# A gated cross-attention block: in one quad of four, the fp16 exponentials as a VectorE copy of the fp32 ones

## Chip, cores and metric

One core of one Trainium2 chip. The metric is the device time of one execution in microseconds (us). "Before" is the kernel as it stands, "after" the kernel with the change.

## What is computed

A Flamingo-like stack of four layers over x of 32 batches x 128 positions x 128 channels. Every layer is a gated attention and a gated feed-forward part. Cut to what matters:

```python
for l in range(4):
    x = x + tanh(g_xattn[l]) * xattn[l](layernorm(x), ctx, ctx)
    x = x + tanh(g_ffn[l]) * ffn[l](layernorm(x))
# attentions 0, 1 and 3: 16 heads of 8 channels; 0 is causal with rotary positions, 1 and 3 are unmasked
scores = einsum('bhqd,bhkd->bhqk', qh, kh) * scale        # 128 x 128 for each batch and head
probs = softmax(scores)
ctx = einsum('bhqk,bhkd->bhqd', probs, vh)
# attention 2: 16 heads of 64; it is another function of the kernel
```

## The kernel before

The kernel is written with hand-placed semaphores; its phases (layer norms, four attentions, four feed-forward parts) follow each other with a meeting of all engines between them. Attentions 0, 1 and 3 come from one function, `narrow_attention(l)`. It takes the 32 batches in 8 groups of 4 and the 16 heads of a batch in 4 quads of 4 heads, so that one unit of work is a quad: 128 partitions x 512 elements. There are 128 quads in each attention.

Precision is kept by halves: a value is split into an fp16 high half and an fp16 low half. For the exponentials `Phi` is the high half, `P32` the fp32 value and `Plo` the low half, P32 - Phi. Each tile has one place for each quad, so that quad q of a batch writes over quad q of the batch before.

What is done for a quad, by engine:

- PE (TensorE): `scores` (L969) for the row maxima, and two batches later `scoresT` (L981), the transposed scores with the maxima taken off; then `values` (L996 to L998), three products for each head, with Phi and Plo.
- DVE (VectorE): `row_max` (L1124) of the scores.
- ACT (ScalarE): `exps`, two exponentials of the same PSUM bank, first to Phi (L1049), then to P32 (L1050); the second one raises `exp_done`.
- POOL (GpSimd): `low_half` (L1212), Plo = P32 - Phi. It waits for `exp_done`, and `values` waits for it through `plo_pool`. POOL does nothing else in the unmasked attentions.

Once in a batch DVE also adds the turned maxima (`bring_in_max`, L1131) and normalises (`normalise`, L1137 and L1140), PE turns the output (L1017) and ACT stores it (L1087). Once in a group there are the projections of the next group and the output projection: ACT and then DVE take the halves of k and q (L1060 and L1182) and of v (L1077 and L1186), ACT stores the output projection (L1069) and DVE adds it to x (L1170, L1173).

Each engine has one list written out by hand, and works strictly in its order. It is a loop over groups g, batches k = 0 to 3 in the group, and quads q. At step (k, q) the batches b0, b1, b2, b3 are at different stages: b0 is the newest, b3 is three batches older. The jobs of a group have places of their own:

```python
slots = {(0, 0): ["yt"], (0, 1): ["kp"] + ["kp2"] * rotary, (0, 2): ["yb"], (0, 3): ["qp"] + ["qp2"] * rotary,
         (2, 3): ["v"]}
```

DVE's list at a step, with the place that the change uses (in the kernel before, DVE_QUADS is empty and nothing is done there):

```python
if q == NORM_STEP and ok(b3, B):
    normalise(b3, (k - 3) % 2)
if ok(b0, B):
    row_max(b0, q, k % 2)
bl, quad = (b2, q - 1) if q else (b3, 3)
if quad in DVE_QUADS and ok(bl, B):
    low_half(bl, quad)
for job in slots.get((k, q), []):
    job_run(job, g, gp)
```

So what belongs to quad 3 of batch b stands on DVE right behind the row maximum of quad 0 of batch b + 3. PE's list at a step is: scores of b0, scoresT of b2, the jobs, then the values of quad q + 1 of b3 (at q = 3 of quad 0 of b2).

Of the kernel before, what the change touches and what calls it, by code (L numbers as in the profile page):

```python
# [14 lines left out]
ACT = mybir.ActivationFunctionType  # L15
# [14 lines left out]
def wait(eng, sem, count):  # L30

    if isinstance(count, int) and count <= 0:
        return
    eng.wait_ge(sem, count)
# [91 lines left out]
def body(nc, A, out, B, upto, ctx):  # L126
# [680 lines left out]
    def narrow_attention(l):  # L807
# [3 lines left out]
        scale = float(dh) ** -0.5  # L811
        rotary, masked = l == 0, l == 0
# [14 lines left out]
        P32 = work.take([4, 512], F32)  # L827
        Phi = work.take([4, 512], FP16)
# [10 lines left out]
        if rotary:  # L839
# [3 lines left out]
        names = ["s_ready", "max_done", "mt_ready", "mt_stored", "st_ready", "exp_done", "plo_dve", "plo_pool", "pv_done",  # L843
                 "rec_done", "o_done", "ot_ready", "ot_stored", "yt_ready", "y_stored", "yb_ready", "x_done", "ctx_staged",
                 "ones_set", "kp_ready", "qp_ready", "k32_done", "q32_done", "v_ready", "hi_k", "hi_q", "hi_v", "lo_kq",
                 "lo_v", "zeros_dve", "zeros_pool", "k_const", "k_wrote", "q_wrote", "k_spread", "q_spread", "turn_done"]
        s = {n: phase_sem("att", n) for n in names}
        w_loaded, w_count = att_loaded[l], att_loads(l)[1]

# [4 lines left out]
        YT = 3  # L854
        OT_STEP, TURN_STEP, BRING_STEP, NORM_STEP = 1, 1, 2, 3
        POOL_QUADS = (0, 1, 2, 3)
        DVE_QUADS = tuple(q for q in range(4) if q not in POOL_QUADS)

        order = []
# [10 lines left out]
        def ok(index, n):  # L870

            return not isinstance(index, int) or 0 <= index < n
# [170 lines left out]
        def scalar(act):  # L1043
            def exps(b, quad):
                ps = PS[2 + quad % 2]
                act.wait_ge(s["st_ready"], 4 * b + quad + 1)
                wait(act, s["pv_done"], 4 * b + quad - 3)
                wait(act, *low_done(b - 1, quad))
                act.activation(Phi[:, quad, :], ps[:], ACT.Exp, scale=scale)  # L1049
                act.activation(P32[:, quad, :], ps[:], ACT.Exp, scale=scale).then_inc(s["exp_done"], 1)  # L1050

            def high_of(kind, src, g, ready, count):

                hl, col = (khl, 1) if kind == "k" else (qhl, 0)
                act.wait_ge(s[ready], count)
                wait(act, s[f"{kind}_wrote"], 48 * g)
                if rotary:
                    act.copy(hl[:, 0, :], src).then_inc(s[f"hi_{kind}"], 1)
                else:
                    act.activation(hl[:, 0, :], src, ACT.Identity, bias=cols[:, l, col:col + 1]).then_inc(s[f"hi_{kind}"], 1)  # L1060

            def job_run(job, g, gp):
                ps = PS[banks[job]]
                if job == "yt":
                    a = g - YT
                    if ok(a, NG):
                        act.wait_ge(s["yt_ready"], a + 1)
                        wait(act, s["yb_ready"], a)
                        act.activation(y32, ps[:], ACT.Identity, scale=cols[:, l, 6:7], bias=cols[:, l, 3:4]).then_inc(s["y_stored"], 1)  # L1069
                elif not ok(g, NG):  # L1070
                    return
                elif job in ("kp", "qp") and not rotary:
                    high_of(job[0], ps[:], g, f"{job}_ready", g + 1)
                elif job == "v":
                    act.wait_ge(s["v_ready"], g + 1)
                    wait(act, s["pv_done"], 16 * (g - 1))
                    act.copy(V[gp][:, :, 0, :, 0:dh], ps[:].rearrange("p (b h d) -> p b h d", b=GB, h=H)).then_inc(s["hi_v"], 1)  # L1077

            def iteration(g, gp):
                for k in range(GB):  # L1080
                    b0, b1, b2, b3, b4 = batches(g, k)
                    for q in range(4):
                        if q == OT_STEP and ok(b4, B):
                            act.wait_ge(s["ot_ready"], b4 + 1)
                            if k == 0:
                                wait(act, s["yt_ready"], g - 2)
                            act.activation(oT[:, 128 * k:128 * k + 128], PS[banks[f"ot{k}"]][:, 0:128], ACT.Identity,  # L1087
                                           bias=cols[:, l, 4:5]).then_inc(s["ot_stored"], 1)
                        if ok(b2, B):
                            exps(b2, q)  # L1090
                        for job in slots.get((k, q), []):
                            job_run(job, g, gp)
                        if rotary and ok(g, NG):
                            if (k, q) == (0, 2):
                                high_of("k", k32, g, "k32_done", g + 1)
                            if (k, q) == (1, 0):
                                high_of("q", q32, g, "q32_done", g + 1)
            rounds(act, iteration)
# [14 lines left out]
        def vector(dve):  # L1113
# [29 lines left out]
            def low_half(b, quad):  # L1143
                dve.wait_ge(s["exp_done"], 4 * b + quad + 1)
                wait(dve, s["pv_done"], 4 * b + quad - 3)
                dve.tensor_tensor(Plo[:, quad, :], P32[:, quad, :], Phi[:, quad, :], ALU.subtract).then_inc(s["plo_dve"], 1)

            def turned_heads(kind, g):

                first = PS[banks[kind + "p"]][:].rearrange("p (b t) -> p b t", b=GB)  # L1150
                second = PS[banks[kind + "p2"]][:].rearrange("p (b t) -> p b t", b=GB)
                dst, i = (k32, 0) if kind == "k" else (q32, 1)
                dve.wait_ge(s[f"{kind}p_ready"], 2 * g + 2)
                dve.tensor_tensor(turn1.rearrange("p (b t) -> p b t", b=GB), first,
                                  rope[:, 0:1, :].to_broadcast([128, GB, 128]), ALU.mult).then_inc(s["turn_done"], 1)
                dve.tensor_tensor(turn2.rearrange("p (b t) -> p b t", b=GB), second,
                                  rope[:, 1:2, :].to_broadcast([128, GB, 128]), ALU.mult).then_inc(s["turn_done"], 1)
                dve.wait_ge(s["turn_done"], 4 * g + 2 * i + 2)
                wait(dve, s["lo_kq"], 2 * (g - 1) + i + 1)
                dve.tensor_tensor(dst, turn1, turn2, ALU.add).then_inc(s[f"{kind}32_done"], 1)  # L1160
                dve.wait_ge(s[f"{kind}32_done"], g + 1)
# [27 lines left out]
            def iteration(g, gp):  # L1189
                for k in range(GB):  # L1190
                    b0, b1, b2, b3, b4 = batches(g, k)
                    for q in range(4):
                        if q == BRING_STEP and ok(b1, B):
                            par, kk, bp = place(gp, k, 1)
                            bring_in_max(b1, f"mt{k}", par, slice(128 * kk, 128 * kk + 128), bp)
# [4 lines that stand above are left out]
                        bl, quad = (b2, q - 1) if q else (b3, 3)  # L1200
                        if quad in DVE_QUADS and ok(bl, B):
                            low_half(bl, quad)
                        for job in slots.get((k, q), []):
                            job_run(job, g, gp)
            rounds(dve, iteration)


        def gpsimd(pool):
            def low_half(b, quad):
                pool.wait_ge(s["exp_done"], 4 * b + quad + 1)  # L1210
                wait(pool, s["pv_done"], 4 * b + quad - 3)
                pool.tensor_tensor(Plo[:, quad, :], P32[:, quad, :], Phi[:, quad, :], ALU.subtract).then_inc(s["plo_pool"], 1)  # L1212

            def iteration(g, gp):
                for k in range(GB):
                    b2 = batches(g, k)[2]
                    for q in range(4):
                        if q in POOL_QUADS and ok(b2, B):
                            low_half(b2, q)
                        if rotary and ok(g, NG) and (k, q) in ((0, 3), (1, 1)):  # L1220
                            kind, x32, hl = ("k", k32, khl) if k == 0 else ("q", q32, qhl)
                            pool.wait_ge(s[f"hi_{kind}"], g + 1)
                            pool.tensor_tensor(hl[:, 1, :], x32, hl[:, 0, :], ALU.subtract).then_inc(s["lo_kq"], 1)
            pool.memset(K[1].rearrange("p c j t -> p (c j t)"), 0.0).then_inc(s["zeros_pool"], 1)
            rounds(pool, iteration)
# [1142 lines left out]
```

## Time and profile before

| | before |
|---|---|
| median of 3 runs | 1785.9 us (1784.46 to 1786.83) |
| profiled execution: time, span | 1788.03 us, 1786.2 us |
| granted TensorE clock over the span | 0.89 |
| busy: PE, DVE, ACT, POOL | 81%, 67%, 64%, 54% |
| attention 1 (second), exponentials from 590.6 to 751 us | 160 us |
| attention 3 (fourth), exponentials from 1416.8 to 1577 us | 160 us |

In the rows below the number behind "x" is a count of instructions. A duration on ACT or DVE is longer than the step to the next instruction where they follow each other closely, since their ends overlap; "[0.60 <-ACT work L1050]" behind a row of the timeline says that the engine sat idle for 0.60 us and what ended it.

### The profile page before, as it was taken

Reading aid. Unit: us, or ns where it says so; the run is one execution under the profiler, and the core shown is the slowest. Engines: PE = TensorE matmul, PEld = TensorE weight load, DVE = VectorE, ACT = ScalarE, POOL = GpSimd, SP = SyncE. Lnnn points to the kernel's source line nnn. Section 1 sums busy time; section 2 is a strip of 40 time slices with the busy share of each in tenths; the row PEclk is TensorE's granted clock in tenths of the full one; section 3 lists DMA queues with packets and bytes.
Section 4 is the critical chain, followed back from the end, with each engine's and each line's share of the span. In section 5 each row is a group of like instructions: output and inputs, shape, how many; then the busy total and the mean of one; then the engine's idle time right before and its main releaser. Section 6 shows DMA issues by size and latency. Waiting matters only on the chain. (4 is left out here: it accounts for less than half of the span.)

```text
span 1786.2 us, 50116 instructions
## 1 busy us (share of the span) xinstructions
PE 1443.7 (81%) x17818; PEld 1009.3 (57%) x17818; DVE 1201.2 (67%) x2780; ACT 1148.9 (64%) x2260; POOL 961.0 (54%) x923
## 2 busy tenths in 40 slices
PE   4689898499994899839968999999977599954886
PEld 2356565255552566624537888888744366643554
DVE  4466665577774777566657999999836577857332
ACT  3267677455553799848766777777743399963443
POOL 3267677234444688824545444444432488974663
PEclk7799998599996999859979999999978699965998
DMA  5312120000002333101000000000002332230110
GB/s 154 84 44 83 43 77 18 7 1 1 1 1 62 90 88 87 37 1 48 1 5 2 3 3 3 3 3 3 3 7 107 90 94 84 69 95 27 45 57 18
DMA packets 75665, 73.58 MB, mean 41 GB/s; under 512 B 10580, under 2 KB 69434, under 8 KB 75204
## 3 DMA queue, kind: packets, MB, share of 16 engines
q1 hardware_dynamic: 72340, 64.50, 12.6%
q0 software_dynamic: 3120, 6.30, 1.2%
q8 instruction: 133, 2.18, 0.5%
q14 instruction: 72, 0.59, 0.1%
HBM read 40.23 MB, written 25.62 MB: 37 GB/s over the span
## 5 line engine op out<-in xcount | busy, mean ns | idle before, releaser
L1212 POOL TENSOR_TENSOR work<-work 128x512 f16<-128x512 f32 x384 | 435.0, 1158 | 152.4 <-ACT work L1050 136.8
L1124 DVE TENSOR_REDUCE work<-bank 128x4 f16<-128x512 f32 x384 | 257.4, 691 | 67.4 <-PE bank L969 65.2
L1049 ACT ACTIVATE work<-bank 128x512 f16<-128x512 f32 x384 | 243.1, 633 | 87.2 <-PE bank L981 80.8
L1050 ACT ACTIVATE work<-bank 128x512 f32<-128x512 f32 x384 | 244.1, 636 | 0.0
L1633 POOL TENSOR_TENSOR work<-work 128x512 f16<-128x512 f32 x112 | 129.6, 1160 | 189.1 <-ACT work L1627 188.0
L784 POOL TENSOR_TENSOR work<-work 128x512 f16<-128x512 f32 x128 | 147.0, 1159 | 147.1 <-ACT work L640 147.0
L1571 PE MATMUL bank<-xnT,stacks 128*128 128x512 f16 x744 | 189.4, 384 | 4.7 <-DVE work L1645 3.9
L969 PE MATMUL bank<-stacks 128*128 128x512 f16 x384 | 149.7, 392 | 31.4 <-DMA stacks<-in_k_rows 21.3
L996 PE MATMUL bank<-stacks,work 128*128 128x9 f16 x1536 | 152.7, 168 | 8.1 <-POOL work L1212 6.3
L981 PE MATMUL bank<-work,stacks 128*128 128x128 f16 x1536 | 150.7, 221 | 1.5 <-ACT work L1050 0.7
L998 PE MATMUL bank<-stacks,work 128*128 128x9 f16 x1536 | 151.5, 167 | 0.0
L997 PE MATMUL bank<-stacks,work 128*128 128x9 f16 x1536 | 151.5, 167 | 0.0
L981 PEld LDWEIGHTS bank<-work,stacks 128*128 128x128 f16 x1536 | 113.5, 98 | 66.9 <-ACT work L1050 13.6
L996 PEld LDWEIGHTS bank<-stacks,work 128*128 128x128 f16 x1536 | 131.9, 97 | 30.3 <-issue 24.6
L1620 ACT ACTIVATE work<-bank 128x512 f32<-128x512 f32 x160 | 95.5, 598 | 83.1 <-PE bank L1571 82.7
L1571 PEld LDWEIGHTS bank<-xnT,stacks 128*128 128x128 f16 x744 | 100.8, 138 | 72.3 <-DVE work L1645 9.9
L997 PEld LDWEIGHTS bank<-stacks,work 128*128 128x128 f16 x1536 | 125.2, 96 | 19.3 <-issue 18.6
L1571 PE MATMUL bank<-work,stacks 128*128 128x512 f16 x480 | 127.9, 379 | 9.0 <-ACT work L1615 4.1
L357 PE MATMUL bank<-ident_f,work 128*128 128x128 f32 x256 | 70.0, 431 | 71.2 <-ACT work L368 49.9
L1655 DVE TENSOR_TENSOR work<-work,bank 128x512 f32<-128x512 f32 x152 | 104.2, 686 | 33.1 <-ACT work L1620 22.7
L345 POOL TENSOR_TENSOR ln_small<-ln_small,minus_half 128x4 f32<-128x4 f32 x64 | 65.5, 1023 | 113.4 <-DVE ln_small L320 113.4
L998 PEld LDWEIGHTS bank<-stacks,work 128*128 128x128 f16 x1536 | 124.1, 96 | 0.0
(278 smaller groups left out, 3785.0 us busy)
## 6 DMA issues: line engine op xcount, KB each, us to landing
heads<-work SPq DMA_DIRECT2D x144, 128.0 KB, 2.4
stacks<-heads SPq DMA_DIRECT2D x192, 96.0 KB
work<-ctxT SPq DMA_DIRECT2D x24, 256.0 KB, 3.6
X<-in_x SPq DMA_DIRECT2D x4, 512.0 KB, 6.9
stacks<-in_ctx SPq DMA_DIRECT2D x4, 512.0 KB, 6.2
W_ffn<-in_F_up SPq DMA_DIRECT2D x1, 2048.0 KB, 7.5
W_ffn<-in_F_down SPq DMA_DIRECT2D x1, 2048.0 KB, 11.9
rows<-X SPq DMA_DIRECT2D x1, 2048.0 KB, 9.4
```

Of the source, the lines that this page charges most:

```text
L784: pool.tensor_tensor(Plo[:, n % 4, :], P32[:, n % 4, :], Phi[:, n % 4, :], ALU.subtract).then_inc(s["plo_pool"], 1)
L969: pe.matmul(ps[:].rearrange("p (h k) -> p h k", h=4), Q[par][:, quad, tok], K[par][:, quad, :, tok], start=not masked, stop=True, skip_gro ...
L981: last = pe.matmul(ps[:, 128 * j:128 * j + 128], K[par][:, quad, j, tok], Q_max[:, bp, quad, :], start=not masked, stop=True, skip_group_c ...
L996: pe.matmul(dst, hi, V[par][:, kk, 0, h, :], start=True, stop=False, skip_group_check=True)
L997: pe.matmul(dst, hi, V[par][:, kk, 1, h, :], start=False, stop=False, skip_group_check=True)
L998: last = pe.matmul(dst, lo, V[par][:, kk, 0, h, :], start=False, stop=True, skip_group_check=True)
L1049: act.activation(Phi[:, quad, :], ps[:], ACT.Exp, scale=scale)
L1050: act.activation(P32[:, quad, :], ps[:], ACT.Exp, scale=scale).then_inc(s["exp_done"], 1)
L1124: dve.tensor_reduce(dst, PS[quad % 2][:].rearrange("p (h k) -> p h k", h=4), AX, ALU.max).then_inc(s["max_done"], 1)
L1212: pool.tensor_tensor(Plo[:, quad, :], P32[:, quad, :], Phi[:, quad, :], ALU.subtract).then_inc(s["plo_pool"], 1)
L1571: last = pe.matmul(dst, a(x), b(y), start=(start and i == 0), stop=(stop and i == 2))
L1633: eng.tensor_tensor(hid16[:, t % NH, 1, :], hid[:, t % 3, :], hid16[:, t % NH, 0, :], ALU.subtract).then_inc(lo_dve if lo_on_dve[t] else l ...
```

## The change

In the two unmasked attentions with heads of 8, ACT no longer makes Phi of quad 3. DVE makes it as a copy of P32 that rounds to fp16 (`high_half`), at the place described above. POOL's subtraction for that quad waits for the copy. The masked attention is left as it is.

```diff
+        CAST_QUADS = () if masked else (3,)
...
-                act.activation(Phi[:, quad, :], ps[:], ACT.Exp, scale=scale)
+                if quad not in CAST_QUADS:
+                    act.activation(Phi[:, quad, :], ps[:], ACT.Exp, scale=scale)
                 act.activation(P32[:, quad, :], ps[:], ACT.Exp, scale=scale).then_inc(s["exp_done"], 1)
...
+            def high_half(b, quad):
+                dve.wait_ge(s["exp_done"], 4 * b + quad + 1)
+                wait(dve, s["pv_done"], 4 * b + quad - 3)
+                wait(dve, s["plo_pool"], 4 * (b - 1) + quad + 1)
+                dve.tensor_copy(Phi[:, quad, :], P32[:, quad, :]).then_inc(s["phi_dve"], 1)
...
                         bl, quad = (b2, q - 1) if q else (b3, 3)
                         if quad in DVE_QUADS and ok(bl, B):
                             low_half(bl, quad)
+                        if quad in CAST_QUADS and ok(bl, B):
+                            high_half(bl, quad)
...
             def low_half(b, quad):                      # on POOL
                 pool.wait_ge(s["exp_done"], 4 * b + quad + 1)
                 wait(pool, s["pv_done"], 4 * b + quad - 3)
+                if quad in CAST_QUADS:
+                    pool.wait_ge(s["phi_dve"], b + 1)
                 pool.tensor_tensor(Plo[:, quad, :], P32[:, quad, :], Phi[:, quad, :], ALU.subtract).then_inc(s["plo_pool"], 1)
```

## Rows read from the trace of the kernel before

**Rows 1.** The page: span and busy time of each engine, with its share.
```profile
span 1786.2 us, 50116 instructions
...
PE 1443.7 (81%) x17818; PEld 1009.3 (57%) x17818; DVE 1201.2 (67%) x2780; ACT 1148.9 (64%) x2260; POOL 961.0 (54%) x923
```

**Rows 2.** Busy time of each engine in the two unmasked attentions.
```profile
core 0: us, PE busy (x) PEld busy (x) DVE busy (x) ACT busy (x) POOL busy (x), PEclk, DMA share, GB/s
590.60:750.40 159.80, 146.17 (x2392) 107.97 (x2391) 122.87 (x267) 150.79 (x310) 141.09 (x126) 1.00 0.30 81
1416.80:1576.60 159.80, 146.28 (x2391) 107.97 (x2392) 122.86 (x267) 150.80 (x311) 141.12 (x126) 1.00 0.27 76
```

**Rows 3.** POOL's instructions between 634 and 717 us, grouped by line.
```profile
L1212 POOL TENSOR_TENSOR work<-work 128x512 f16<-128x512 f32 x62 | 70.3, 1158 | 13.2 <-ACT work L1050 8.7 <-PE bank L998 4.1
```

**Rows 4.** Timeline of POOL, one group of the second attention (batches 16 to 19).
```profile
start us, us, engine line op out<-in xcount [idle before <-releaser]
671.96 12.35 POOL L1212 TENSOR_TENSOR work<-work 128x512 f16<-128x512 f32 x11
684.91 1.15 POOL L1212 TENSOR_TENSOR work<-work 128x512 f16<-128x512 f32 x1 [0.60 <-ACT work L1050]
687.27 1.16 POOL L1212 TENSOR_TENSOR work<-work 128x512 f16<-128x512 f32 x1 [1.21 <-ACT work L1050]
689.11 1.16 POOL L1212 TENSOR_TENSOR work<-work 128x512 f16<-128x512 f32 x1 [0.68 <-PE bank L998]
690.90 1.16 POOL L1212 TENSOR_TENSOR work<-work 128x512 f16<-128x512 f32 x1 [0.63 <-ACT work L1050]
692.29 5.76 POOL L1212 TENSOR_TENSOR work<-work 128x512 f16<-128x512 f32 x5 [0.23 <-ACT work L1050]
```

**Rows 5.** Timeline of DVE, the same group.
```profile
677.47 0.69 DVE L1186 TENSOR_TENSOR stacks<-bank,stacks 128x512 f16<-128x512 f32 x1 [1.36 <-ACT stacks L1077]
678.08 1.28 DVE L1124 TENSOR_REDUCE work<-bank 128x4 f16<-128x512 f32 x2
...
680.70 1.46 DVE L1124 TENSOR_REDUCE work<-bank 128x4 f16<-128x512 f32 x2
...
685.62 0.75 DVE L1182 SCALAR_TENSOR_TENSOR work<-bank,cols,work 128x512 f16<-128x512 f32 x1 [1.72 <-ACT work L1060]
...
690.77 1.29 DVE L1124 TENSOR_REDUCE work<-bank 128x4 f16<-128x512 f32 x2
...
693.39 1.88 DVE L1124 TENSOR_REDUCE work<-bank 128x4 f16<-128x512 f32 x3
```

**Rows 6.** Timeline of ACT, the same group.
```profile
675.76 0.70 ACT L1049 ACTIVATE work<-bank 128x512 f16<-128x512 f32 x1
676.24 0.72 ACT L1050 ACTIVATE work<-bank 128x512 f32<-128x512 f32 x1
676.72 0.72 ACT L1077 CAST stacks<-bank 128x512 f16<-128x512 f32 x1
...
684.13 0.63 ACT L1050 ACTIVATE work<-bank 128x512 f32<-128x512 f32 x1
684.90 0.69 ACT L1060 ACTIVATE work<-bank,cols 128x512 f16<-128x512 f32 x1
```

**Rows 7.** DVE's instructions by form: casts and scalings from SBUF to SBUF.
```profile
L1653 DVE TENSOR_SCALAR work<-work 128x512 f32<-128x512 f32 x8 | 3.4, 429 | 10.5 <-ACT work L1620 10.5
L1497 DVE CAST work<-work 128x256 bf16<-128x256 f32 x4 | 1.0, 287 | 0.0
L1497 DVE CAST work<-work 128x128 bf16<-128x128 f32 x4 | 0.7, 219 | 0.0
```

**Rows 8.** Timeline of all engines around a scaling in the second feed-forward part.
```profile
817.09 1.16 POOL L1633 TENSOR_TENSOR work<-work 128x512 f16<-128x512 f32 x1 [1.18 <-ACT work L1627]
...
818.05 0.48 DVE L1653 TENSOR_SCALAR work<-work 128x512 f32<-128x512 f32 x1 [0.82 <-ACT work L1620]
```

**Rows 9.** Timeline of all engines around L1160 in the masked attention.
```profile
100.60 1.16 POOL L1223 TENSOR_TENSOR work<-work 128x512 f16<-128x512 f32 x1
...
101.42 0.89 DVE L1160 TENSOR_TENSOR work<-W_att 128x512 f32<-128x512 f32 x1
```

**Rows 10.** Line L1160, all 16: shortest, median and longest duration in ns.
```profile
L1160 DVE TENSOR_TENSOR work<-W_att x16: 691/693/966, 46.2 to 254.6; 128x512 f32<-128x512 f32 x16
```

More of the change, by code:

```diff
@@ L845, in narrow_attention @@
                  "ones_set", "kp_ready", "qp_ready", "k32_done", "q32_done", "v_ready", "hi_k", "hi_q", "hi_v", "lo_kq",
-                 "lo_v", "zeros_dve", "zeros_pool", "k_const", "k_wrote", "q_wrote", "k_spread", "q_spread", "turn_done"]
+                 "lo_v", "zeros_dve", "zeros_pool", "phi_dve", "k_const", "k_wrote", "q_wrote", "k_spread", "q_spread", "turn_done"]
         s = {n: phase_sem("att", n) for n in names}
```

## The prediction, made before the result was known

> **What bounds the kernel now.** I read the page first: no engine is busy over the whole span [rows 1], so shares of the span decide nothing, and the change touches only attentions 1 and 3. I then cut out these two stretches [rows 2]. Both last 159.8 us from first to last quad, and are alike to 0.1 us in every engine. PE and ACT look busiest (146 and 151 us), DVE has most room (123 us), POOL lies between (141 us). The busy sums still don't say who sets the pace; for that one looks for an engine without gaps, and at what ends the gaps of the others.
>
> POOL's timeline of one group tells it [rows 4]. Its first row is 11 subtractions in 12.35 us: each begins (12.35 - 1.16) / 10 = 1.12 us after the one before, with no idle time, so four quads take 4.48 us and POOL is the bound there. With the "x5" row behind it this holds for three batches of each group. In the fourth, where the group's projections fall, POOL idles five times: 0.60 + 1.21 + 0.68 + 0.63 + 0.23 = 3.35 us. Between 634 and 717 us, four groups, it idles for 13.2 us [rows 3], which is the same 3.3 a group. So a group takes 16 x 1.12 + 3.35 = 21.3 us. Whatever makes a POOL instruction of the three closely packed batches late is paid in full; the fourth has some room.
>
> **What is removed.** ACT's first exponential of quad 3, 64 in all. ACT starts its instructions 0.48 us apart (675.76, 676.24, 676.72), though each is listed with 0.7 us [rows 6], so 0.48 us is what goes, 31 us over both stages if ACT set the pace. It doesn't where POOL has no gap. What gains are ACT's instructions behind quad 3.
>
> **What is added.** A DVE copy of 128x512, fp32 to fp16, from SBUF to SBUF, 64 of them. The trace has casts of 256 and 128 columns with 287 and 219 ns [rows 7]: 0.53 ns a column, so 287 + 256 x 0.53 = 423 ns for 512. The scaling of the same size without a cast has 429 ns. I take 0.42 us; the upper bound is 0.69 us, the rate of the sum of two SBUF tensors [rows 10]. And two hops: exp_done to DVE, phi_dve to POOL. A hop from ACT to POOL is 684.13 + 0.63 = 684.76 to 684.91, 0.15 us [rows 4, 6]; I take 0.15 into POOL.
>
> **Where the copy stands.** It is queued on DVE behind the row maximum of quad 0 three batches later. I compare the end of that maximum with the start of the subtraction that will now wait for it, batch by batch:
>
> - Batch 16 (first of a group). The subtraction of quad 3 is the sixth of the row of 11: 671.96 + 5 x 1.12 = 677.55. The maximum ends at 678.08 + 0.69 = 678.77, 1.2 us later. The reason is the v job: DVE waits until 677.47 for ACT's L1077 [rows 5, 6]. That ACT instruction is behind quad 3's exponentials and comes 0.48 us earlier, so the maximum ends at 678.29, the copy at 678.71, and POOL starts at 678.86: 1.31 us late, on the bound.
> - Batch 17. The subtraction is the tenth, at 682.04, or 683.35 with the 1.31. The maximum is the second of the row at 680.70 and ends at 682.16 [rows 5]. It hangs on the scores of PE, which stand behind the values of the subtractions that are now late; I put it at 682.7. The copy would just fit. But POOL is then in the subtraction of quad 2, and here the trace shows a hold. An addition on DVE with two SBUF inputs (L1160) began at 101.42 beside a POOL subtraction that ended at 101.76, and took 0.89 us where its fastest took 691 ns [rows 9, 10]: it ended 0.55 us behind POOL's end, the time its 512 columns need. The scaling L1653, which reads one SBUF tensor at two columns a cycle as the copy does, began at 818.05, POOL ended at 818.25, and it ended at 818.53, 0.28 behind [rows 8]. So the copy waits for POOL's end and POOL for the copy: 0.28 + 0.15 + 0.04 (the overlap of two POOL instructions) = 0.48 us, however early the maximum is.
> - Batch 19, the last of a group, is like batch 17: maximum at 693.99 + 0.69, subtraction at 694.66. 0.48 us.
> - Batch 18, with the projections. The subtraction starts at 689.11, the maximum ends at 690.77 + 0.69 = 691.46 [rows 4, 5], 2.35 us later, since DVE works without a gap from 685.62, when ACT's L1060 released it. With the copy and the hop POOL gets quad 3 at 692.03, then 1.12 us each: quad 3 of batch 19 would be due at 696.51 instead of 694.66, 1.85 us late. That swallows most of the 1.79 us (1.31 + 0.48) brought along, but L1060 and with it DVE's chain are late themselves: its place in ACT's list is behind two quads whose scores PE makes only after late values. Followed through PE's list (values 0.3 us, scores 0.4, transposed scores 0.4 behind a subtraction 1.31 us late) it is 0.25 to 1.0 us later. So the group leaves with 2.1 to 2.85 us, plus the 0.48 of batch 19: 2.6 to 3.3 us. I take 3.0.
>
> **A rule of the Trainium skill.** The page "SBUF — State Buffer", section "Who interferes with whom", says that VectorE in a two-port mode, copies and casts between SBUF tiles among them, and GpSimd exclude each other: whichever starts first keeps the shared port pair for its whole instruction and the other stands still. [Rows 8, 9] agree, with 0.28 and 0.55 us behind POOL's end. By that rule batches 17 and 19 cost the 0.48 us each; without it nothing.
>
> **The sum.** A stage has 8 groups. Seven go as above: 7 x 3.0 = 21 us. In the last one no maxima and no projections are left, the copies are early and only held: 4 x 0.48 = 1.9 us. 23 us a stage, 46 us for both, from the 1786.2 us of the profiled span; the execution's own time, 1788.0, and the median, 1785.9, lie within 0.12% of that, so I add to 1786: 1832 us. With 2.6 and 3.3 us a group it is 1826 and 1836. A copy of 0.69 us instead of 0.42 adds 0.27 in batches 16 and 18, 7 x 0.54 x 2 = 8 us: 1840; if such a slower copy weren't held, the other batches would be cheaper, so that bound isn't passed from there.
>
> **Rivals.**
>
> 1. No hold. Batches 17, 19 and the last group (18 a stage) cost nothing: 46 - 2 x 18 x 0.48 = 29 us, 1815 us. Against it: two rows that show the hold.
> 2. More piles up. If batch 18 takes in nothing of the 1.79 us, a group leaves with 1.79 + 1.85 + 0.48 = 4.12 us: 2 x (7 x 4.12 + 1.9) = 61 us, 1847 us. PE then idles more and the granted clock, 1.00 in both stages [rows 2], may fall for a while, which no row here prices. Against it: POOL's 3.35 us of idle time there.
> 3. Faster: ACT sets the pace of the fourth batch. L1060 is behind two shortened quads, and if it came 0.96 us earlier, DVE's chain and the end of the gap would too: 14 x 0.96 = 13 us, 1773 us; if ACT set it everywhere, 31 us, 1755. It decides only if the maximum ends 0.57 us (copy and hop) before POOL would start quad 3. In rows 4 and 5 it ends 1.2, 0.1, 2.35 and 0.0 us after. For it: ACT is the busiest engine in rows 2.
> 4. No change: the copy is late, but ACT's 0.48 us and POOL's 3.35 us of room pay for it all: 1786 us.
>
> **Chances.** Forecast 0.57, rival 1 0.13, rival 2 0.15, rival 3 0.09, rival 4 0.06. The range reaches from below rival 1 (1808: its boundary cost at the low end, 0.4 us a group less) to above rival 2 (1856): 0.85 of the chance. The forecast alone has 1822 to 1843. A difference of 0.2% (3.6 us) is about what a measurement of this kernel can tell from no change. Faster 0.09, same 0.05, slower 0.86.
>
> **What the profile would show.** ACT has 64 instructions fewer of L1049's kind, and DVE 64 casts of about 0.42 us where POOL is idle, longer ones (up to 1.1 us more) where it is in quad 2, each ending 0.28 us behind POOL. POOL's idle time, 3.3 us a group now, has a new releaser, the DVE copy, in every batch; a group takes about 24.3 us and a stage 183. PE's idle time before values, put down to POOL, grows. I am wrong if the maxima stand further ahead once POOL is late, so that the late batch 16 costs only the 0.48 us; if copies overlap subtractions; or if the fourth batch takes in all that was brought along.

## The result and the profile after

The changed kernel takes 1840.0 us (median of 4 runs, 1838.35 to 1840.18) against 1786.4 us: ratio 1.0299, interval 1.0281 to 1.0317. It is 54 us slower; the forecast was 1832 us, with 1808 to 1856 as its range.

The page of the changed kernel, its span and busy times (before: [rows 1]):
```profile
span 1838.0 us, 50216 instructions
...
PE 1461.0 (79%) x17818; PEld 1020.0 (55%) x17818; DVE 1245.9 (68%) x2844; ACT 1132.7 (62%) x2196; POOL 961.7 (52%) x923
```

The two unmasked attentions, cut from first to last quad (before: [rows 2]):
```profile
core 0: us, PE busy (x) PEld busy (x) DVE busy (x) ACT busy (x) POOL busy (x), PEclk, DMA share, GB/s
590.10:777.80 187.70, 156.18 (x2406) 114.09 (x2406) 144.12 (x297) 143.34 (x279) 143.56 (x128) 0.91 0.25 68
1443.50:1631.10 187.60, 156.17 (x2406) 114.27 (x2406) 144.06 (x297) 143.36 (x279) 143.56 (x128) 0.91 0.23 64
```
These two cuts don't end at the same instruction: the one of [rows 2] stops two subtractions before the last (x126), this one has all 128. All 128 subtractions of attention 1 put both on the same footing, before and then after:
```profile
L1212 POOL TENSOR_TENSOR work<-work 128x512 f16<-128x512 f32 x128 | 144.4, 1159 | 42.6 <-ACT work L1050 36.1 <-PE bank L998 5.9
L1224 POOL TENSOR_TENSOR work<-work 128x512 f16<-128x512 f32 x128 | 144.7, 1160 | 69.1 <-ACT work L1052 33.9 <-DVE work L1154 33.7 <-PE bank L999 1.4
```
Of the idle time, 25.1 and 24.9 us lie before the first subtraction, ahead of the stage. So POOL's work took 144.4 + 17.5 = 161.9 us before and 144.7 + 44.2 = 188.9 us now: 27 us more a stage, 54 for both, which is the whole loss. By the cuts above ACT lost 7.5 us of work, DVE gained 21, and PE gained 10 at a granted clock of 0.91 instead of 1.00; POOL's work is unchanged. On POOL all of the growth is waiting.

POOL's instructions between 634 and 717 us, grouped by line (before: [rows 3]):
```profile
L1224 POOL TENSOR_TENSOR work<-work 128x512 f16<-128x512 f32 x55 | 62.1, 1157 | 20.2 <-DVE work L1154 16.1 <-ACT work L1052 4.0
```
In the same 83 us POOL does 55 subtractions instead of 62, its idle time grew from 13.2 to 20.2 us, and 16.1 us of it are now ended by the copy, DVE L1154. Before, nothing of DVE stood among the releasers.

The timeline of POOL for batches 16 to 19, cut at 688.8 and 713.5 us (before: [rows 4]):
```profile
688.72 2.28 POOL L1224 TENSOR_TENSOR work<-work 128x512 f16<-128x512 f32 x2
692.09 4.49 POOL L1224 TENSOR_TENSOR work<-work 128x512 f16<-128x512 f32 x4 [1.08 <-DVE work L1154]
697.11 3.50 POOL L1224 TENSOR_TENSOR work<-work 128x512 f16<-128x512 f32 x3 [0.53 <-DVE work L1154]
701.73 1.15 POOL L1224 TENSOR_TENSOR work<-work 128x512 f16<-128x512 f32 x1 [1.11 <-ACT work L1052]
706.39 4.50 POOL L1224 TENSOR_TENSOR work<-work 128x512 f16<-128x512 f32 x4 [3.51 <-DVE work L1154]
711.35 2.27 POOL L1224 TENSOR_TENSOR work<-work 128x512 f16<-128x512 f32 x2 [0.46 <-DVE work L1154]
```
Four gaps in this group are ended by the copy, one in each batch: 1.08, 0.53, 3.51 and 0.46 us. With the 1.11 us that ACT ended it is 6.7 us of idle time in this group, against 3.35.

The timeline of DVE, the same group (before: [rows 5]):
```profile
690.38 0.69 DVE L1194 TENSOR_TENSOR stacks<-bank,stacks 128x512 f16<-128x512 f32 x1 [0.91 <-ACT stacks L1079]
690.99 0.69 DVE L1126 TENSOR_REDUCE work<-bank 128x4 f16<-128x512 f32 x1
691.59 0.42 DVE L1154 CAST work<-work 128x512 f16<-128x512 f32 x1
...
696.01 0.70 DVE L1126 TENSOR_REDUCE work<-bank 128x4 f16<-128x512 f32 x1 [0.95 <-PE bank L970]
696.62 0.42 DVE L1154 CAST work<-work 128x512 f16<-128x512 f32 x1
...
705.30 0.69 DVE L1126 TENSOR_REDUCE work<-bank 128x4 f16<-128x512 f32 x1
705.90 0.42 DVE L1154 CAST work<-work 128x512 f16<-128x512 f32 x1
...
710.08 1.09 DVE L1154 CAST work<-work 128x512 f16<-128x512 f32 x1
```
The first copy, of batch 16, stands behind the v job and the row maximum, that of batch 17 behind a row maximum that waited for PE, that of batch 18 behind the projections; with POOL idle they take 0.42 us. The last, in batch 19, met a subtraction of POOL that ended at 706.39 + 4.50 = 710.89, and ended 0.28 us behind it, at 711.17.

### The profile page after: what moved, and what is told of

It reads as the page before. It is cut to its first block and busy times, and to the rows that moved or that the text cites. A ratio compares the mean times of both kernels' runs of the same rounds, so it can differ in the third digit from the quotient of the medians.

```text
span 1838.0 us, 50216 instructions
## 1 busy us (share of the span) xinstructions
PE 1461.0 (79%) x17818; PEld 1020.0 (55%) x17818; DVE 1245.9 (68%) x2844; ACT 1132.7 (62%) x2196; POOL 961.7 (52%) x923
## 5 line engine op out<-in xcount | busy, mean ns | idle before, releaser
L1126 DVE TENSOR_REDUCE work<-bank 128x4 f16<-128x512 f32 x384 | 263.6, 691 | 74.9 <-PE bank L970 71.2
L1051 ACT ACTIVATE work<-bank 128x512 f16<-128x512 f32 x320 | 192.5, 602 | 112.2 <-PE bank L982 100.0
L1052 ACT ACTIVATE work<-bank 128x512 f32<-128x512 f32 x384 | 229.0, 601 | 31.4 <-PE bank L982 30.8
L970 PE MATMUL bank<-stacks 128*128 128x512 f16 x384 | 158.0, 414 | 30.1 <-DMA stacks<-in_k_rows 21.2
L982 PEld LDWEIGHTS bank<-work,stacks 128*128 128x128 f16 x1536 | 124.1, 103 | 67.9 <-issue 14.0
L982 PE MATMUL bank<-work,stacks 128*128 128x128 f16 x1536 | 158.8, 229 | 1.0 <-ACT work L1052 0.7
L1632 ACT ACTIVATE work<-bank 128x512 f32<-128x512 f32 x160 | 95.4, 597 | 83.2 <-PE bank L1583 82.8
L998 PEld LDWEIGHTS bank<-stacks,work 128*128 128x128 f16 x1536 | 126.9, 98 | 20.9 <-issue 20.2
```

The costliest lines, as they stand in the source:

```text
L970: pe.matmul(ps[:].rearrange("p (h k) -> p h k", h=4), Q[par][:, quad, tok], K[par][:, quad, :, tok], start=not masked, stop=True, skip_gro ...
L982: last = pe.matmul(ps[:, 128 * j:128 * j + 128], K[par][:, quad, j, tok], Q_max[:, bp, quad, :], start=not masked, stop=True, skip_group_c ...
L998: pe.matmul(dst, hi, V[par][:, kk, 1, h, :], start=False, stop=False, skip_group_check=True)
L1126: dve.tensor_reduce(dst, PS[quad % 2][:].rearrange("p (h k) -> p h k", h=4), AX, ALU.max).then_inc(s["max_done"], 1)
```

## The experiments

Theory A is the forecast's mechanism: POOL waits for a copy that comes late in two batches of four, and in the other two is held by POOL itself. Each diff is against the changed kernel unless the text says otherwise, and acts in attentions 1 and 3 alone; the kernel before ran beside each and took 1785.6 to 1786.1 us.

**What each part does alone.** First ScalarE's saving, without copy or wait:

```diff
-                        if quad in CAST_QUADS and ok(bl, B):
-                            high_half(bl, quad)
...
-                if quad in CAST_QUADS:
-                    pool.wait_ge(s["phi_dve"], b + 1)
```


> Left out: the copy and GpSimd's wait for it; the fp16 exponentials of quad 3 aren't computed in the unmasked attentions (zeros stand in their place). This is ScalarE's saving alone. Theory A: GpSimd has no gap in three batches of four, so little comes of it: 1776 to 1786 us. Rival (ScalarE paces the projection batch): 13 us faster, 1773 us. Rival (it paces everything): 31 us faster, 1755 us.

Measured: 1782.6 us, ratio 0.9984 (0.9974 to 0.9993). So 64 instructions fewer on the engine that is busiest in rows 2 bring 3 us. Both sizes of rival 3 (13 and 31 us faster) fall.

Then the saving taken back, with copy and wait left in:

```diff
-                if quad not in CAST_QUADS:
-                    act.activation(Phi[:, quad, :], ps[:], ACT.Exp, scale=scale)
+                act.activation(Phi[:, quad, :], ps[:], ACT.Exp, scale=scale)
...
-                dve.tensor_copy(Phi[:, quad, :], P32[:, quad, :]).then_inc(s["phi_dve"], 1)
+                dve.tensor_copy(spare, P32[:, quad, :]).then_inc(s["phi_dve"], 1)
```


> The changed kernel, but ScalarE still makes all four fp16 exponentials; the copy goes into a spare tile and GpSimd waits for it as in the changed kernel. So only the saving on ScalarE is taken back. Theory A (GpSimd sets the pace, ScalarE's saving acts only through the v job in the first batch of a group): 14 times 0.48 us more, 1847 us, at most 1855. Rival (ScalarE's saving is worth its 0.48 us in every batch): 31 us more, 1871 us.

Measured: 1846.1 us (1.0343, 1.0325 to 1.0360), 6 us above the changed kernel, the size that theory A gives it.

From that one POOL's wait was taken out as well:

```diff
                 wait(act, *low_done(b - 1, quad))
+                if quad in CAST_QUADS:
+                    wait(act, s["phi_dve"], b)
...
-                if quad in CAST_QUADS:
-                    pool.wait_ge(s["phi_dve"], b + 1)
```


> ScalarE makes all four fp16 exponentials; the copy goes to a spare tile at the late place and GpSimd doesn't wait for it (ScalarE waits for it before it writes the fp32 tile again). It is the added VectorE work and the hold alone. Theory A: what costs most is that GpSimd waits for the late copy; left are 0.42 us on VectorE's chain in the projection batch (14 times) and the 0.19 us by which a copy between two GpSimd instructions stretches the second (48 times): 1795 to 1805 us. Rival (VectorE's added time is the cost): 1830 us or more.

Measured: 1813.6 us (1.0160, 1.0143 to 1.0177), between the two expectations and above mine: theory A had put too little on a copy without a wait. A copy that nobody on POOL waits for costs 27 us by itself; POOL's wait for it costs 32 more (1846.1 - 1813.6). The line of the copy in this kernel, shortest, median and longest in ns:
```profile
L1157 DVE CAST work<-work x64: 417/982/1411, 594.6 to 1598.3; 128x512 f16<-128x512 f32 x64
```
Its median has grown to 982 ns: POOL, which no longer waits, nearly always has a subtraction under way when the copy comes. That left open whether the 27 us were DVE's added work or the hold. So the same kernel was run with another instruction, a maximum over one element each, which takes longer (0.67 us, against 0.42 for a copy with POOL idle) but, if theory A is right, isn't held:

```diff
-                dve.tensor_copy(spare, P32[:, quad, :]).then_inc(s["phi_dve"], 1)
+                dve.tensor_reduce(spare, P32[:, quad, :].rearrange("p (n k) -> p n k", k=1), AX, ALU.max).then_inc(s["phi_dve"], 1)
```


> As the kernel whose copy nobody waits for on GpSimd (spare tile, late place, ScalarE makes all exponentials; 1813.6 us), but with the maximum over one element in place of the copy: 0.69 us each and not held, where the copy stood 0.8 to 1.4 us beside GpSimd. If the 27 us that it cost come from the hold (VectorE standing still, GpSimd's next instruction stretched), this one has 1792 to 1804 us though its instruction is longer. If they come from VectorE's added work, it is 1820 us or more.

Measured: 1790.7 us (1.0027, 1.0017 to 1.0036), just below the band. The line of its reduction:
```profile
L1157 DVE TENSOR_REDUCE work<-work x64: 672/674/689, 595.9 to 1582.7; 128x512 f16<-128x512 f32 x64
```
All 64 last between 672 and 689 ns, whatever POOL does. DVE's work, 43 us of it, costs 5 us; the hold cost 23 (1813.6 - 1790.7), by DVE standing still and by POOL's stretched instructions together (POOL's longest took 1412 ns in the kernel with the copy, 1187 ns in this one).

**The place.** The copy just behind the row maximum of its own step, ahead of the jobs:

```diff
-                        if quad in CAST_QUADS and ok(bl, B):
-                            high_half(bl, quad)
+                        if q in CAST_QUADS and ok(b2, B):
+                            high_half(b2, q)
```


> The changed kernel with the copy moved on VectorE from behind the row maximum of quad 0 three batches later to just behind the row maximum of the step in which its exponential is made (four row maxima earlier in the list, ahead of the group's v and q jobs). Theory A (what costs is the late place in the first and the projection batch, and the hold by GpSimd in the others): the late places go, the hold of 0.48 us stays in all 64 batches, less what the projection batch takes in: 1798 to 1817 us, each copy ends 0.28 us behind a GpSimd subtraction. Rival (the hold doesn't matter, only the place does): 1786 us or less. Rival (VectorE's added work itself is the cost): stays at 1840 us.

Measured: 1802.5 us (1.0096, 1.0079 to 1.0113), inside theory A's band: the place is worth 37.5 of the 54 us. The rest shows in two ways. Where POOL waited for a held copy it idled 0.45 us, as in the changed kernel. Where the copy came a step ahead, nobody idled, but the POOL instruction behind it was stretched. Two lines of the timeline of all engines in this kernel:
```profile
656.00 0.71 DVE L1154 CAST work<-work 128x512 f16<-128x512 f32 x1
656.39 1.34 POOL L1224 TENSOR_TENSOR work<-work 128x512 f16<-128x512 f32 x1
```
The copy waited for the subtraction before (0.71 instead of 0.42 us), and ended at 656.71, after the next one's start; that one took 1.34 us instead of 1.16. The hold works both ways.

The early place with the unheld instruction:

> The same early place, but the copy is made by a maximum over one element each (0.69 us instead of 0.42, one SBUF input at one column a cycle). Theory A: this form isn't held by GpSimd, lasts 0.69 us every time, and both costs are gone: 1778 to 1792 us, about the kernel before. Rival (the place alone matters, no hold): as the early copy, or up to 17 us more for its 64 times 0.27 us. Rival (VectorE's added work is the cost): over 1850 us.

Measured: 1792.0 us (1.0037, 1.0023 to 1.0052), at the top edge of the band, and 10 us below the early copy. POOL's idle time between 634 and 717 us in this kernel:
```profile
L1224 POOL TENSOR_TENSOR work<-work 128x512 f16<-128x512 f32 x60 | 67.7, 1158 | 16.0 <-DVE work L1154 10.1 <-ACT work L1052 5.4
```
The 10.1 us that the reduction ended are four waits (the waits of POOL, same stretch), the longest 2.5 us, one in each group's projection batch. If all that is left is there, it can be avoided there; the test below stands at ScalarE's exponential, VectorE's copy and GpSimd's wait, whose count is fitted to three copies in four batches:

```diff
+        def cast(k, quad):                              # k: place of the step in the group; the batch is two older
+            return quad in CAST_QUADS and (k - 2) % 4 != 2
```


> The early, unheld copy (1792.0 us), but only in three batches of four: in the batch whose copy falls into the group's projections ScalarE keeps its fp16 exponential. The early, unheld copy left the other batches at 4.45 to 4.56 us and made the projection batch some 1 us longer. If its 6 us over the kernel before come from VectorE's chain there, this one has 1780 to 1786 us; if they are spread over all copies, 1790 us.

Measured: 1782.3 us (0.9978, 0.9969 to 0.9987), the one version with quad 3's fp16 half made on DVE that beats the kernel before, by 4 us, about what ScalarE's saving alone brought. Its POOL idles 12.7 us in the same stretch and nothing of DVE ends any listed part of it:
```profile
L1231 POOL TENSOR_TENSOR work<-work 128x512 f16<-128x512 f32 x63 | 71.5, 1162 | 12.7 <-ACT work L1059 10.5 <-PE bank L1006 1.6
```

**The late place with the unheld instruction**, the diff of the reduction made on the changed kernel:

> The changed kernel with the copy at its own late place, made by a maximum over one element each: 0.69 us, not held. Theory A: in the first and the projection batch it is 0.27 us longer; where the copy was held it began 0.6 to 0.8 us ahead of GpSimd's end, so that 0.69 us from there cost 0.1 to 0.4 us less than the hold. Both cancel: 1834 to 1844 us, and GpSimd's idle time before quad 3 of a group's last batch falls from 0.45 us to under 0.2. Rival (no hold, the held durations have another cause): 64 times 0.27 us more, 1857 us.

Measured: 1852.8 us (1.0370, 1.0353 to 1.0388), neither band. The reductions last 674 to 686 ns, so the hold was gone. In the late batches their 0.27 us went on top, 14 times 0.54 us, by estimate 7.6 of the 13 us over the changed kernel. In the last batch of a group they began 0.47 to 0.58 us ahead of POOL's end, later than expected, and POOL idled 0.27 to 0.38 us there, not under 0.2. The rest goes with TensorE's granted clock, which was 0.86 over attention 1 here and 0.91 in the changed kernel. The longest wait for a first copy of a group came behind the stretch with the lowest clock:
```profile
664.50:671.90 7.40, 7.40 (x106) 6.22 (x104) 5.00 (x10) 5.51 (x13) 4.53 (x4) 0.71 0.38 101
...
671.92 4.50 POOL L1224 TENSOR_TENSOR work<-work 128x512 f16<-128x512 f32 x4 [2.86 <-DVE work L1154]
```
In the changed kernel POOL waited 1.10 us at this place. Why the clock was lower here, and how much of the rest it makes, no run separates. At a late place a short, held copy beats a long, free one.

**Two attempts at relieving POOL**, the bound of three batches in four: the kernel before, with DVE making the subtraction of quad 3, at the late and at the early place.

```diff
-        POOL_QUADS = (0, 1, 2, 3)
+        POOL_QUADS = (0, 1, 2, 3) if masked else (0, 1, 2)
```


> The kernel before (no copy), but in the unmasked attentions VectorE makes quad 3's subtraction, at the same place behind the row maximum three batches later; GpSimd has three quads. If GpSimd's 1.12 us a quad is the bound in three batches of four, it is relieved: 3 times 1.12 + 0.55 = 3.9 us a batch for the shared part, then ScalarE at 8 times 0.48 + 0.26 = 4.1 us is next: up to 0.36 us in 48 batches, 17 us, but VectorE's chain in the projection batch grows by 0.6 to 0.7 us, 14 times, 9 us: 1773 to 1787 us. Rival (GpSimd isn't the bound): 1795 us or more.

> As the last one, with the subtraction at the early place, right behind the row maximum of its own step and ahead of the jobs. PE needs the result only three steps later, so the early place has nothing to win where the late one was enough, and VectorE may stand waiting for the exponential: equal to the late one within 6 us. If the late place makes PE wait for quad 3's low half, this one is faster.

Measured: 1820.4 us (1.0191, 1.0174 to 1.0208) and 1797.4 us (1.0064, 1.0047 to 1.0081). In the first, the expected gain missed, and the time lies in the rival's band (1795 us or more: GpSimd isn't the bound). In the second, the two places are not equal; it is faster, as was expected if PE waits for the late low half, and at the late place PE did: 21.1 us in all ended by L1146, none at the early one. The durations in the first of the two, DVE's subtraction and POOL's:
```profile
L1146 DVE TENSOR_TENSOR work<-work x64: 680/704/1617, 594.3 to 1610.3; 128x512 f16<-128x512 f32 x64
...
L1212 POOL TENSOR_TENSOR work<-work x320: 1146/1157/1625, 79.9 to 1609.5; 128x512 f16<-128x512 f32 x160
```
DVE stood up to 0.94 us, and POOL's instructions were stretched by up to 0.47. POOL had fewer instructions, and idled more, mostly until ACT. So taking a quad from POOL gained nothing, and this pair doesn't support POOL as the bound. It doesn't refute it either, since the hold and PE's waits came in its place; which would have won without them isn't shown. The place again mattered, 23 us between the two.

## Why the prediction was right

- **The bound.** POOL's growth is all waiting, as in the sum, and its pace held: in the early, unheld version its timeline has 14 subtractions in 15.87 us between two projection batches, (15.87 - 1.16) / 13 = 1.13 us apart. ScalarE's saving alone is worth 3 us, in the full change 6. In batch 16 it didn't act as I had it: ACT's v job (L1079) then waited 0.37 us for PE's product instead of starting 0.48 us earlier. Through which instructions the 6 us come isn't shown. That POOL is the bound rests on its rows without gaps and on what its waits add up to; the attempts at relieving it don't confirm it.
- **The copy's 0.42 us.** 0.41 to 0.42 us where POOL was idle.
- **The first batch, 1.31 us late.** POOL idled 1.08 us in the rows above, and 1.1 to 1.6 us in the seven groups of the stage, 1.28 on average: right.
- **The held batches, 0.48 us.** 0.46 us in batch 19 with the copy's end 0.28 us behind POOL's, and 0.53 in batch 17, where the copy came just as POOL ended and wasn't held: there the size is right by luck, for the row maximum, not the hold, made it late. The hold itself cost 23 us between two kernels that differ only in the copying instruction. Without it the forecast would have been 1815 us. The rule of the Trainium skill, "SBUF — State Buffer", section "Who interferes with whom", is that such a copy and a GpSimd instruction exclude each other; the trace agrees. By the same section a `tensor_reduce` on trn2 never contends with GpSimd; the 64 durations of 672 to 689 ns agree.
- **The projection batch, 0.3 to 1.06 us.** This term was mis-sized. POOL idles 1.11 + 3.51 = 4.6 us there against 3.35, 1.3 us more, since DVE's chain, released by L1062 at 700.17, is itself further behind; over the seven groups it is 0.7 to 2.4 us more. This group adds 3.3 us and not 3.0.
- **The stage.** I had 23 us more a stage; it is 27. Gap by gap, POOL's idle time in attention 1 grew by 4.1, 4.9, 3.5, 3.1, 3.3, 4.7 and 2.6 us in the seven groups, 3.7 on average, and by 0.9 us in the last group, for which I had 1.9. Four groups of the second attention, cut near the first quad of their projection batch:
```profile
core 0: us, PE busy (x) PEld busy (x) DVE busy (x) ACT busy (x) POOL busy (x), PEclk, DMA share, GB/s
649.50:673.80 24.30, 19.69 (x311) 14.17 (x310) 19.64 (x40) 18.72 (x37) 18.04 (x18) 1.00 0.29 78
673.80:698.20 24.40, 20.09 (x310) 14.62 (x308) 18.67 (x40) 18.07 (x36) 18.01 (x17) 0.93 0.28 78
698.20:723.40 25.20, 21.41 (x306) 15.25 (x307) 19.23 (x40) 18.25 (x36) 18.09 (x17) 0.87 0.28 73
723.40:747.50 24.10, 19.59 (x311) 14.26 (x310) 19.42 (x40) 18.40 (x37) 16.96 (x16) 0.99 0.31 90
```
  Three are close to the forecast's 24.3 us, the longest has the lowest granted clock. It was 1.00 throughout before [rows 2] and is 0.91 over the stage now. What the clock does can be read at the first copy of a group, which comes behind PE's product, ACT's L1079 and DVE's L1194. The stretch ahead of that copy in the group above and in the next, and POOL's wait in the next:
```profile
686.50:692.00 5.50, 5.33 (x102) 4.48 (x99) 4.42 (x10) 4.64 (x11) 4.50 (x4) 1.00 0.56 159
711.00:717.50 6.50, 6.50 (x107) 5.46 (x105) 4.86 (x11) 5.00 (x11) 4.57 (x5) 0.79 0.48 115
...
717.44 4.49 POOL L1224 TENSOR_TENSOR work<-work 128x512 f16<-128x512 f32 x4 [1.59 <-DVE work L1154]
```
  At 1.00 PE had a gap there and POOL waited 1.08 us; at 0.79 PE was busy for all of the 6.50 us and POOL waited 1.59. In both attentions it is so: six groups with a clock of 1.00 in these 6 us waited 1.08 to 1.10 us, four with 0.78 to 0.83 waited 1.59 or 1.60. The forecast left the clock out of the sum and named it only under rival 2. That it makes the groups longer is read from this agreement; no run changed the clock alone.
- **A thing that was not in the sum.** The forecast priced only POOL's path. The hold also makes DVE stand still, for 1187 - 416 = 771 ns at most in the changed kernel, with the row maxima queued behind the copy. Without any wait of POOL for the copy, its work and the hold came to 27 us, where theory A expected 9 to 19. Taken apart in this order, the 54 us are 27 for the copy, 32 for POOL's wait, and 6 less by ACT's saving; the forecast put them all on the wait. In the changed kernel the two lie over each other on POOL's path, and that the sum came out within 8 us owes something to luck.

Rival 1 (no hold) is refuted by the pair 1813.6 and 1790.7 us, rival 3 (ACT's pace) by the saving alone, rival 4 by the result. Rival 2 points in the right direction: the projection batch took in less than forecast, and the granted clock fell; it had 61 us, too much.

## What to carry to other kernels

Ask of an instruction that moves between engines where it will stand in the new engine's order: here the same copy cost 54 us at one place and 17 us four row maxima earlier. Beside a busy POOL choose DVE's form by whether it is held, not by its time alone; an instruction 60% longer saved 10 to 23 us where it didn't come late, and lost 13 where it did. And price a wait on the engine that has no gaps, not on the one that is busiest.

## What the runs showed of the hardware

The hold is mutual. A DVE copy that met a POOL subtraction ended 0.28 us behind it, and if POOL's next subtraction followed directly, that one took 1.34 us instead of 1.16 (1.41 at most). With a subtraction on DVE, two SBUF inputs, POOL's went up to 1.63 us. The longest copy of all runs took 1.45 us, which is about one whole subtraction and 0.28: in these runs no copy was passed over for a second subtraction.
